# A transformer layer on eight cores: the start of the projections in another order

### What is the reference?

```python
h = layernorm(x)                      # 2048 x 1024 a core
Q, K, V = h @ wq, h @ wk, h @ wv      # 1024 x 1024 each: the changed stage is its start
GQ, GK, GV = h @ wgq, pool(h @ wgk), pool(h @ wgv)
local = window_attention(Q, K, V)     # 16 heads, causal window of 256
rem = softmax(GQ @ GK.T) @ GV @ r_out_w
a = (sigmoid(Q . gate_local_w) * local + sigmoid(Q . gate_remote_w) * rem) @ w_out
x = x + layernorm(a)
x = x + layernorm(ternary_ffn(quantize(layernorm(x))))
```

### What does the change do?

On ScalarE the copy of the first sum (U1 of unit 0) goes behind the loop of roots and copies. On TensorE the transposes of tiles 4 and 5 go among the first products, product 7 of unit 0 goes ahead of product 5 of unit 1, and product 1 of unit 2 goes behind products 4 and 3 of unit 0. VectorE makes two pieces of S1 ahead of the last normalisation, makes S2 of the first half (GpSimd did), and does the gate work of the first weights and the copy of block 22 ahead of the pooling. GpSimd makes t1 of the first weights early, t2 to t4 once S1 is there, and then t1 of the second weights ahead of S4.

```diff
--- before.py
+++ after.py
@@ -226,7 +226,7 @@
         a_exp, a_pt, a_ao, a_rs2 = sem("a_exp"), sem("a_pt"), sem("a_ao"), sem("a_rs2")
         a_rs3, a_kT, a_rs4, a_n4 = sem("a_rs3"), sem("a_kT"), sem("a_rs4"), sem("a_n4")
 
-        v_st1 = sem("v_st1")
+        v_st1, v_s2 = sem("v_st1"), sem("v_s2")
         v_step, v_var1, v_h, v_pool = sem("v_step"), sem("v_var1"), sem("v_h"), sem("v_pool")
         v_gl, v_gr2 = sem("v_gl"), sem("v_gr2")
         v_eps, v_zero, v_wgc = sem("v_eps"), sem("v_zero"), sem("v_wgc")
@@ -492,8 +492,10 @@
             def wait_weights(u, p):
 
                 P, r = divmod(u, 12)
-                if p in (5, 6, 7, 3):
-                    E.wait_ge({5: v_s1, 6: g_s2, 7: v_s3, 3: g_s4}[p], 4 * P + 4)
+                if p == 6:
+                    E.wait_ge(g_s2 if P else v_s2, 4)
+                elif p in (5, 7, 3):
+                    E.wait_ge({5: v_s1, 7: v_s3, 3: g_s4}[p], 4 * P + 4)
                 if r >= 8:
                     if p in (1, 2, 3):
                         E.wait_ge(d_vB[{1: 0, 2: 1, 3: 3}[p]], 16)
@@ -582,15 +584,17 @@
                 if u:
                     product_4(u - 1)
                     product_3(u - 1)
+                if u == 1:
+                    product_1(2)
                 if 3 <= u < 7:
                     transpose_h(2 * u + 3)
                 product_6(u)
+                if 0 < u < NUNIT - 1:
+                    product_2(u + 1)
+                product_7(u)
                 if u == 0:
                     product_5(1)
-                elif u < NUNIT - 1:
-                    product_2(u + 1)
-                product_7(u)
-                if u < NUNIT - 2:
+                elif u < NUNIT - 2:
                     product_1(u + 2)
                 if 2 <= u < 6:
                     transpose_h(2 * u + 4)
@@ -603,10 +607,12 @@
                     if j == 0:
                         E.wait_ge(d_wl[n], 16)
                     piece(n, 1, bank_x(n), j, p_1)
-                    if n == 0 and j < 3:
+                    if n == 0:
                         transpose_h(j + 1)
+                    elif j == 3:
+                        transpose_h(5)
                     piece(n, 2, bank_z(n), j, p_2)
-            for t in range(4, 8):
+            for t in range(6, 8):
                 transpose_h(t)
 
             def latents():
@@ -1005,9 +1011,17 @@
                         E.reduce_sum(wg_s[:, :, 16 + 2 * p:18 + 2 * p], heads, axis=AX
                                      ).then_inc(v_gr2 if right else v_gl, 1)
 
-            def sums(P, n):
+            def second_sums():
 
                 for j in range(4):
+                    cols = slice(128 * j, 128 * (j + 1))
+                    E.wait_ge(v_s1, j + 1)
+                    E.tensor_tensor(h_sum[1][:, :, cols], h_sum[0][:, :, cols], hfm[:, 0, 0:4, cols],
+                                    OP.subtract).then_inc(v_s2, 1)
+
+            def sums(P, n, tiles=range(4)):
+
+                for j in tiles:
                     cols = slice(128 * j, 128 * (j + 1))
                     E.wait_ge(a_hT, 2 * (8 * P + 4 + j) + 2)
                     if P:
@@ -1053,17 +1067,24 @@
                 if t < 7:
                     statistics(t + 1)
                 normalise(t)
-            sums(0, 1)
+                if t == 6:
+                    sums(0, 1, (0, 1))
+            sums(0, 1, (2, 3))
+            second_sums()
             block_11(0)
             sums(0, 3)
             block_11(1)
+            gate_weights(0, 0)
+            block_22(0)
+            pool(0)
+            pool(1)
             for n in range(NUNIT):
-                if n < 2:
-                    pool(4 * n)
-                    pool(4 * n + 1)
+                if n == 1:
+                    pool(4)
+                    pool(5)
                 if 2 <= n < 6:
                     ln1(2 * n + 4)
-                if n < 4:
+                if 0 < n < 4:
                     gate_weights(n, 0)
                 elif n == 4:
                     pool(8)
@@ -1081,7 +1102,8 @@
                     pool(2 * n + 2)
                 if 0 < n < NUNIT - 1:
                     block_11(n + 1)
-                block_22(n)
+                if n:
+                    block_22(n)
                 if n < 2:
                     pool(4 * n + 2)
                     pool(4 * n + 3)
@@ -1432,8 +1454,7 @@
                 if t < 7:
                     rs1(t + 1)
                 hT_out(t)
-                if t == 3:
-                    partial(0, U1, p_1, a_u1, v_c11)
+            partial(0, U1, p_1, a_u1, v_c11)
             store(0, 0, v_c11)
             partial(1, U1, p_1, a_u1, v_c11)
             store(1, 0, v_c11)
@@ -1637,21 +1658,30 @@
             ending()
 
         def gpsimd_program(E):
-            def weight_sums(i):
+            def first_sum(i):
 
                 slot = i % 2
-                b11, b21, b12, b22 = [w_raw[slot][:, c] for c in range(4)]
-                t1, t2, t3, t4 = [w_sum[slot][:, c] for c in range(4)]
                 E.wait_ge(d_wl[slot], 16 * (i // 2 + 1))
                 E.wait_ge(d_wr[slot], 16 * (i // 2 + 1))
                 if i >= 2:
                     E.wait_ge(p_3, projection(i - 2) + 1)
-                E.tensor_tensor(t1, b12, b11, OP.subtract).then_inc(g_t, 1)
+                E.tensor_tensor(w_sum[slot][:, 0], w_raw[slot][:, 2], w_raw[slot][:, 0], OP.subtract
+                                ).then_inc(g_t, 1)
+
+            def other_sums(i):
+
+                slot = i % 2
+                b21, b12, b22 = [w_raw[slot][:, c] for c in range(1, 4)]
+                t1, t2, t3, t4 = [w_sum[slot][:, c] for c in range(4)]
                 E.wait_ge(g_t, 4 * i + 1)
                 E.tensor_tensor(t2, b22, t1, OP.subtract).then_inc(g_t, 1)
                 E.tensor_tensor(t3, b22, b12, OP.subtract).then_inc(g_t, 1)
                 E.wait_ge(g_t, 4 * i + 3)
                 E.tensor_tensor(t4, b21, t2, OP.subtract).then_inc(g_t, 1)
+
+            def weight_sums(i):
+                first_sum(i)
+                other_sums(i)
 
             def value_weight_sums():
 
@@ -1670,16 +1700,15 @@
 
             def sums(P):
 
-                for j in range(4):
+                for j in range(4 if P else 0):
                     cols = slice(128 * j, 128 * (j + 1))
                     E.wait_ge(v_s1, 4 * P + j + 1)
-                    if P:
-                        E.wait_ge(p_6, 12)
+                    E.wait_ge(p_6, 12)
                     E.tensor_tensor(h_sum[1][:, :, cols], h_sum[0][:, :, cols], hfm[:, 2 * P, 0:4, cols],
                                     OP.subtract).then_inc(g_s2, 1)
                 for j in range(4):
                     cols = slice(128 * j, 128 * (j + 1))
-                    E.wait_ge(g_s2, 4 * P + j + 1)
+                    E.wait_ge(g_s2 if P else v_s2, j + 1)
                     if P:
                         E.wait_ge(p_3, 12)
                     E.tensor_tensor(h_sum[3][:, :, cols], hfm[:, 2 * P, 4:8, cols], h_sum[1][:, :, cols],
@@ -1696,10 +1725,12 @@
                 E.wait_ge(g_pk, n + 1)
                 E.tensor_scalar(out, out, 1.0, None, OP.subtract).then_inc(g_tern, 1)
 
-            E.wait_ge(v_h, 7)
-            weight_sums(0)
+            first_sum(0)
+            E.wait_ge(v_s1, 4)
+            other_sums(0)
+            first_sum(1)
             sums(0)
-            weight_sums(1)
+            other_sums(1)
             for i in range(2, 8):
                 weight_sums(i)
             value_weight_sums()
```

### What did one profiled run look like?

How to read it: one execution, slowest core, us unless ns; L and a number is a source line. 1 busy time by engine, 2 the same in 40 slices (tenths; PEclk the granted TensorE clock), 3 DMA queues, 4 the chain that set the end, 5 groups by cost and what they waited for, 6 DMA issues and landing times.

```text
span 1391.4 us, 28747 instructions; the slowest of 8 cores (1381.0 to 1391.4 us)
## 1 busy us (share of the span) xinstructions
PE 1306.7 (94%) x10012; PEld 741.0 (53%) x10040; DVE 664.2 (48%) x1409; ACT 374.6 (27%) x1069; POOL 480.9 (35%) x405
## 2 busy tenths in 40 slices
PE   5599999999999999998699998999999999999995
PEld 5244444444444444555465566566666666666652
DVE  4976421002000000000444343678778888788885
ACT  2211211111010110102211012445544554455442
POOL 0711217000321210000211113666666666666641
PEclk9899999999999999999998999999999999999998
DMA  8235523112232313242566443322222332222211
GB/s 224 81 120 143 175 71 96 31 53 69 69 97 76 91 46 105 107 152 73 152 174 191 134 143 112 137 79 78 93 94 94 113 103 93 93 94 93 78 47 46
DMA packets 76572, 143.28 MB, mean 103 GB/s; under 512 B 5520, under 2 KB 47248, under 8 KB 75408
## 3 DMA queue, kind: packets, MB, share of 16 engines
q1 hardware_dynamic: 36880, 114.18, 26.3%
q10 hardware_dynamic: 39552, 27.27, 6.1%
HBM read 97.26 MB, written 44.17 MB: 102 GB/s over the span
## 4 chain that ended last, share of the span: by engine, by line
PE 82%; DMA 6%; DVE 4%; issue 3%; ACT 2%; SPq 1%; POOL 1%; ACTq 0%; DVEq 0%; POOLq 0%
PE ppS L523 18%; PE pp L827 14%; PE ppS L519 8%; PE pp L523 8%; PE pp L519 5%; PE pp L804 5%; PE ppS L744 5%; PE pp L763 4%; PE pp L700 3%; PE pp L662 3%; PE pp L851 3%; DMA gr_d<-grT 2%; DMA grb<-gr_d 1%; PE pp L619 1%; PE pp L474 1%
## 5 line engine op out<-in xcount | busy, mean ns | idle before, releaser
L1725 POOL TENSOR_SCALAR Pb<-Pb,small 128x256 f32<-128x256 f32 (+1 forms) x256 | 256.1, 1015 | 202.2 <-DVE small L1193 202.2
L523 PE MATMUL ppS<-S,wt 128*128 128x512 f32 x320 | 146.1, 601 | 7.3 <-DVE S L1017 5.6
L1649 POOL TENSOR_TENSOR wt<-wr 128x512 f32<-128x512 f32 x16 | 20.2, 1265 | 379.9 <-DMA wr<-wq 192.2
L1047 DVE SCALAR_TENSOR_TENSOR stage<-ppS,U 128x512 f32<-128x512 f32 x24 | 16.6, 692 | 249.5 <-PE ppS L523 147.8
L827 PE MATMUL pp<-wob,mix 128*128 128x512 f32 x248 | 124.6, 606 | 0.6 <-issue 0.6
L827 PE MATMUL pp<-woa,mix 128*128 128x512 f32 x248 | 124.9, 606 | 0.0
L1533 ACT ACTIVATE Pb<-ppS,small 128x256 f32<-128x256 f32 (+1 forms) x256 | 116.5, 473 | 3.8 <-DVE small L1182 3.7
L1695 POOL CAST tern<-pkt 128x512 bf16<-128x512 int32 x16 | 9.7, 609 | 281.3 <-DVE pkt L1103 281.3
L523 PEld LDWEIGHTS ppS<-S,wt 128*128 128x128 f32 x320 | 61.1, 193 | 82.1 <-issue 82.1
L763 PEld LDWEIGHTS pp<-identt,Pb 128*128 128x128 f32 x496 | 59.8, 141 | 76.2 <-issue 75.6
L700 PE MATMUL pp<-lpT,Gp 128*128 128x256 f32 (+1 forms) x320 | 87.4, 413 | 13.2 <-DVE rst L1153 12.9
(11 more groups left out here) (172 smaller groups left out, 2186.8 us busy)
## 6 DMA issues: line engine op xcount, KB each, us to landing
xr<-x SPq DMA_DIRECT2D x16, 512.0 KB, 5.5
wr<-wq SPq DMA_DIRECT2D x16, 512.0 KB, 6.0
q_d<-stage ACTq DMA_DIRECT2D x32, 256.0 KB, 3.6
wr<-wk SPq DMA_DIRECT2D x16, 512.0 KB, 4.3
k_d<-stage ACTq DMA_DIRECT2D x32, 256.0 KB, 2.6
v_d<-stage ACTq DMA_DIRECT2D x32, 256.0 KB, 2.1
grb<-gr_d SPq DMA_DIRECT2D x16, 512.0 KB, 6.8
rem_d<-rst SPq DMA_DIRECT2D x32, 256.0 KB, 3.1
```

Of the source, the lines that this page charges most:

```text
L523: i = E.matmul(bank, b[:, k], a[:, k], start=start and k == 0, stop=(k == 3), skip_group_check=True)
L1725: i = E.tensor_scalar(Pb[d % 2][:, j, 256 - n:256], Pb[d % 2][:, j, 256 - n:256], col(c_r + 4 * (d % 2) + j), None, OP.mult)
```

### What were the times without the change?

| | |
|---|---|
| time, median of 3 runs | 1410.82 us (1398.14 to 1557.04) |
| profiled execution, its own time | 1393.02 us |
| its span, slowest core | 1391.4 us (cores 1381.0 to 1391.4) |
| mean granted TensorE clock | 0.981 to 0.988 |
| TensorE matmul busy | 1306.7 us (94%) |
| VectorE, ScalarE, GpSimd busy | 664.2, 374.6, 480.9 us |

### What did the forecast say?

TensorE was taken to bound the kernel (1306.7 of 1391.4 us busy), with idle time before 75 us to win. Gains of 9 to 10 us less about 3 us give 6 to 7 us; 1402 less 7 is 1395 us, range 1383 to 1409 us.

### What happened to the run time?

Change in run time: -0.82%.

The changed kernel takes 1388.2 us (median of 20 runs), the kernel before 1407.08 us (20 runs); the ratio is 0.9918, 95% interval 0.9889 to 0.9947. The ratio leaves out the executions in which the chip ran in a slower state, which the medians include, so it is not the ratio of the medians. By the ratio the change is worth about 11.5 us of 1407, at least 7.5 us.

What follows compares the result with a forecast made beforehand.

Steps and rivals of the forecast that it cites:

- undisturbed level of 1402 us: Starting time of the kernel before, about 1402 us (times from 1393.0 to 1410.8 us), from which 7 us were subtracted.
- S1 near 43 us and product 5 there too: First stage: S1 should end near 43 us, not 48.5 us, so product 5 starts 5 to 6 us earlier.
- 3 us gained: First stage on TensorE: products 7 and 5 of unit 1 end near 63 us instead of 66.0 us.
- this lower clock behind the new waits: Waits before products 6 and 7 keep TensorE at its lower clock; with unit 3's load 9 us late, near 1406 us.
- The load for unit 2 is covered, 4.7 and 1.7 us: Product 1 of unit 2, about 7 us later in order: 4.7 us of wait and 1.7 us of slow matmuls saved.
- About 3 us go back: Load for unit 3: issued near 80 us, 6 us to land, TensorE asks near 83 us; about 3 us lost.
- The sum of 6 to 7 us: Net gain expected to reach the end: 9 to 10 us by 73 us, less about 3 us at unit 3's load.

### Why was the prediction right, and where two of its terms were wrong?

The main cause of the measured gain is that TensorE no longer waits for the weights of unit 2: 4.7 us of idle TensorE and 1.6 us of slow matmuls behind it on core 4 (eight matmuls in 5.24 us before, 3.60 us after). Moving product 1 of unit 2 behind products 4 and 3, alone, on the kernel before, brings 4.4 us of the 5.7 us that the changed kernel has won when product 5 of unit 2 starts (medians of the 8 cores: 95.9 us before, 91.5 us with that move alone, 90.2 us changed).

- **The time.** 1395 us was forecast, 1383 to 1409 us as the range, no change beyond 2%; it is 1388.2 us. The forecast was an undisturbed level of 1402 us less 7 us. That level was the step that was off: 1402 us is the middle between an execution of 1393.0 us, in which no core ran at a lower clock, and one of 1410.8 us. In 27 executions of the kernel before in which no core's mean clock was under 0.975 the median is 1393.8 us, and in 17 such ones of the changed kernel it is 1388.1 us. So the level was some 8 us too high, and the gain of 7 us about 1 us too large, not too small.
- **S1 near 43 us and product 5 there too: right.** Product 5 starts at 42.99 us on core 4 instead of 48.73 us; a piece of S1 takes 0.69 us, where 0.65 us was estimated.
- **"3 us gained" by the end of product 5 of unit 1: wrong.** The forecast let product 7 of unit 0 and product 5 of unit 1 start at 56 us with S3 and take 7.1 us. They end near 66.8 us on core 4, 66.0 us before. S3 was ready at 55.0 us, but product 7 started at 57.14 us: it also needs U2, the copy that ScalarE makes behind product 6, and ScalarE has a store in front of that which waits for block 11 of unit 1 (an output block that VectorE makes behind S3). Then the 16 matmuls took 9.63 us, not 7.11 us, at a granted clock of 0.81 (mean of 56 to 72 us) instead of 0.95. The forecast named this lower clock behind the new waits as a sign of a higher time and left it out of the sum; it was the larger part, 2.5 us of the 3.8 us by which the two products ended too late. Most of the idle time had only moved: 5.62 us before product 5 became 1.77 us there and 4.28 us before product 7. The new start by itself, with all orders of before, gave 0.4 us. All the other reorderings without it brought product 5 of unit 2 to the same place as the whole change (90.1 us). So on top of those, roots, transposes, S1 in parts and S2 on VectorE together are worth nothing that can be seen. With the gate work in its old place it may differ: there the start and the swap of products 7 and 5 together moved it from 91.5 us to 90.2 us, and no run parts the two.
- **The load for unit 2 is covered, 4.7 and 1.7 us: right (1.6 us measured), and the main cause.** Put back alone in the changed kernel, product 1 of unit 2 waits 0.3 to 1.7 us again, less than before because the load is issued 2.6 us earlier there. Either covers most of the wait, so they overlap: taken out of the changed kernel alone, the late product costs about 1 us and the early gate work nothing.
- **"About 3 us go back" at the load for unit 3: wrong.** TensorE waits at most 0.4 us for it, since it comes there at 87 us and not at 83 us. This miss and the one above have the same root, TensorE 4 us late, and cancel: 3.8 us were not won and about 3 us were not given back. That the sum of 6 to 7 us came near the 5.7 us is luck to that extent.
- **What the forecast didn't have.** Product 7 of unit 0 ahead of product 5 of unit 1 looks like a cost (alone it let product 5 of unit 2 start 1.2 us later) and is needed all the same as soon as block 22 (the output block that waits for product 7's copy U3) stands early in VectorE's queue. With product 1 late and the old start, VectorE stood 5.64 us for that copy without the swap and 2.12 us with it, and product 5 of unit 2 started at 96.2 us (six cores) instead of 90.1 us.

What stays open: by the ratio the times differ by 11.5 us (7.5 to 15.6 us), inside the traces by 5.7 to 6.0 us. Eight of the 20 executions of the kernel before lie from 1405.0 to 1410.8 us, and only one of the changed kernel does (1405.56 us, with cores 6 and 7 at 0.966 and 0.968). The clocks of those eight are not on record, but in later rounds all 14 executions of the kernel before from 1402.5 to 1411.6 us had two or four cores at 0.962 to 0.970, and none of the 27 below 1398.1 us had. So the upper group is very likely the clock's doing. Whether the change has a part in how seldom it comes is not shown: the changed kernel was free of it in 17 of 20 executions, but with product 1 of unit 2 put back in none of 5, and with product 5 of unit 1 put back ahead of product 7 of unit 0 in 1 of 5. The fastest executions of the two differ by 4.9 us (1389.83 and 1384.91 us), which fits the 5.7 us.

### What carries over to other kernels?

An early start is worth only what the next shared resource leaves of it. Before you estimate a gain, follow the queue of each engine that feeds the bounding one, in program order, to the first thing that they all wait for; here the work moved onto VectorE cost 5.7 us of the 5.8 us by which its input came earlier. A wait for a load was removed most cheaply here by moving the product that asks for it behind two that don't need it: three changed lines gave 4.4 of 5.7 us. And an in-order engine should not be given an early slot for work whose input comes late: it stops everything behind it.

### What did the runs show of the hardware?

- A sum of 128x512 f32 on VectorE takes 0.69 us with GpSimd idle and 1.4 to 1.7 us with GpSimd adding at the same time; GpSimd's own goes from 1.27 us to 1.5 to 1.8 us. Side by side, four of VectorE's took 6.16 us and four of GpSimd's 6.72 us. The Trainium skill, "SBUF — State Buffer", section "Who interferes with whom", has one port pair that both share under an exclusive lock; the slowing agrees with it, but a whole turn of both (1.5 to 1.7 us) is shorter than their two times alone (0.69 + 1.27 = 1.96 us), so here one does not stand still for the whole of the other, as a lock held for the full instruction would have it.
- After a wait of 4.74 us eight matmuls took 5.24 us, after one of 1.51 us they took 3.67 us, made up of matmuls of 0.86 us or 0.43 us apiece, which are the lower and the upper of the two clock levels, 1.2 and 2.4 GHz. Waits of 2.28 us were followed by either (5.37 us for eight on core 4 and 3.67 us on core 3 of the changed kernel with product 5 of unit 1 put back ahead of product 7). The slow stretch follows idle time, but not each idle time.
- In some executions two or four of the eight cores run for a part of the program at a granted clock of 0.81 although TensorE is always busy. In the trace of the changed kernel with product 1 of unit 2 put back, cores 6 and 7 have 0.82 in the mean from 60 to 200 us, and 8 matmuls take 4.38 us on core 6; cores 4 and 5 beside them have 0.99 and 1.00, and 8 matmuls take 3.60 us. In the changed kernel's own trace cores 6 and 7 have 0.79 and 0.81 from 700 to 810 us, and core 4 has 0.94. These cores took 1416.7 and 1410.4 us in the first trace, 1404.0 and 1394.1 us in the second, and all others from 1376.6 to 1390.3 us. A change of 5 us is seen beside that only by times inside the trace, or in executions without such cores. What starts these stretches is not shown.
